# A two-model kernel on eight cores: norm factors of the last two stages taken once per token, turned and spread by matrix products, and the unread products of the last head pair resized

## The chip, the cores and the metric

The kernel runs on all 8 cores of one Trainium2 chip. Every core runs the same program on its own data and no core talks to another. The metric is the device time in microseconds (us) of the slowest core. TensorE is written PE (its weight loads PEld), VectorE DVE, ScalarE ACT, GpSimd POOL, and the queue that starts the transfers SP.

## The reference, cut to what matters

Two models follow each other on four sequences of 512 tokens with 128 channels: a gated delta-rule layer with 16 heads, then two layers of windowed attention with a feed-forward part. All of it is float32. What the change touches is the head norm at the end of the first model, the root-mean-square norm ahead of its feed-forward part, a plain layer norm, and the layer norm inside each attention layer:

```python
y = y * jax.lax.rsqrt(jnp.mean(y * y, axis=-1, keepdims=True) + EPS) * head_norm_w
y = x + y @ out_w * gate
y2 = rmsnorm(y, ff_norm_w)
y = y + jax.nn.silu(y2 @ ff_w1) * (y2 @ ff_w3) @ ff_w2
...
x = x + o @ wo
h = shift_token(x)
mu = h.mean(-1, keepdims=True)
var = h.var(-1, keepdims=True)
h = (h - mu) / jnp.sqrt(var + 1e-05) * lg + lb
h = h @ w1 + b1
a, g = jnp.split(h, 2, axis=-1)
h = a * jax.nn.gelu(g, approximate=False)
x = x + h @ w2 + b2
```

A norm factor is one number for a token. Channels lie on the partitions here, so a token is a column.

## The kernel before

Two cores share a sequence. Each holds 512 columns, of which the last 384 (`TF`, three blocks of 128, `NCF` = 3) are carried through the later stages. The order of all work on every engine is written out by hand, and semaphores join the engines.

Stage A norms and convolves the input. Stage B walks the eight head pairs; one pair is prepared while the chain of the pair before is walked. The last pair has nothing to be prepared behind it and is walked by a short chain between PE, DVE and ACT after the loop. It ends in `sum_y`, `rms`, `invert_y`, the scaling to `yn`, `turn_y` (three transposes), `copy_yT` and `project`. `add_out(LP)` adds the pair before. Between them PE runs `keep_busy`: products that nobody reads. Stage C (`stage_c`) is the feed-forward part of the first model and the plain layer norm. Stage D (`stage_d`) is the two attention layers.

In stages C and D the 384 columns go in two groups (`GROUPS`), 256 and 128 wide. A norm goes like this: ACT squares, PE multiplies the squares by `mean_w` (128x128, all 1/128), which leaves the mean on all 128 partitions, ACT takes the root of it at full size (`sd`), DVE the reciprocal at full size (`rs`), and DVE multiplies. `centred` is the product with I - 1/128, `variance` the mean of its squares, both in PSUM. In stage D `shifted_sum` makes the sum ahead of the norm, `layer_norm` the norm, `hidden` the products with `w1` (for each group first the gelu half, then the other), `gate_hidden` their joining and `last_product` the one with `w2`. Every DVE operation named here stands in one in-order queue, as does everything on PE and ACT.

A float32 product is issued as two matmuls with a weight load each; rows of the trace count both, rows of the order count the product once.

## Time and profile before

| | us |
|---|---|
| three runs | 412.86, 412.96, 414.38 (median 412.96) |
| the profiled execution's own time | 412.78 |
| its span on the slowest core (core 1) | 411.0 |
| spans of the eight cores | 407.8 to 411.0 |
| PE busy on core 1 | 366.1 (89%) |
| DVE busy | 275.6 (67%) |
| ACT busy | 164.9 (40%) |
| POOL busy | 158.1 (38%) |

The span runs from the first to the last instruction of a core; 1.8 us lie around it. All times below are us from the start of core 1's span unless another core is named. The last pair is walked from about 259 to 282, stage C runs from 282.5 to 302.5, the two attention layers from there to the end. A busy PE says little here, since the unread products count as busy. The granted clock is printed as a share of 2.4 GHz, so 0.50 is 1.2 GHz.

### The profile page before, as it was taken

What the parts mean: (1) busy time and instruction counts of PE and PEld (TensorE: products, weight loads), DVE (VectorE), ACT (ScalarE), POOL (GpSimd) and SP (SyncE); (2) the same over time, 40 slices, a digit from 0 to 9 for tenths busy, and PEclk for the clock granted to TensorE, in tenths of its full rate; (3) what the DMA queues carried; (4) which work ended last, traced back from release to release, by engine and by line L of the source; (5) the groups of instructions that cost most, each with busy time, mean ns of one, the idle gap of its engine ahead of it and who ended that gap; (6) DMA issues with size and microseconds to landing.
All of it is one profiled execution on the core that took longest, in us unless ns stands there. A gap on an engine that the chain in (4) does not pass through costs nothing. (4 is left out here: it accounts for less than half of the span.)

```text
span 411.0 us, 15236 instructions; the slowest of 8 cores (407.8 to 411.0 us)
## 1 busy us (share of the span) xinstructions
PE 366.1 (89%) x6586; PEld 278.3 (68%) x6586; DVE 275.6 (67%) x570; ACT 164.9 (40%) x342; POOL 158.1 (38%) x229
## 2 busy tenths in 40 slices
PE   2769989989999999999999899899997789987895
PEld 1346868868878878779679588754845675556754
DVE  4348687886985986977977875545368644595543
ACT  3532534335235245253343223222424473544733
POOL 0518576695384293484464563102012000111020
PEclk9987999999999999999999999869999899998999
DMA  6886000000000000000000000000001010010100
GB/s 175 235 247 177 5 3 3 3 4 3 3 3 5 3 4 3 2 3 5 2 3 5 3 3 3 3 2 0 2 0 26 2 28 2 1 28 0 28 2 19
DMA packets 8726, 10.76 MB, mean 26 GB/s; under 512 B 1194, under 2 KB 6740, under 8 KB 8660
## 3 DMA queue, kind: packets, MB, share of 16 engines
q1 hardware_dynamic: 8660, 9.79, 8.8%
q8 instruction: 52, 0.85, 0.8%
q14 instruction: 14, 0.11, 0.1%
HBM read 8.53 MB, written 0.20 MB: 21 GB/s over the span
## 5 line engine op out<-in xcount | busy, mean ns | idle before, releaser
L471 PE MATMUL b_wk<-b_td,b_em 64*64 64x64 f32 x1280 | 46.7, 220 | 4.1 <-DVE b_em L1022 3.7
L851 ACT ACTIVATE b_ysb<-b_wk 128x512 f32<-128x512 f32 x40 | 23.9, 597 | 58.8 <-PE b_wk L471 58.8
L471 PEld LDWEIGHTS b_wk<-b_td,b_em 64*64 64x64 f32 x1280 | 41.6, 135 | 7.1 <-DVE b_em L1022 5.9
L1299 POOL TENSOR_TENSOR b_mt<-b_mt,b_em 128x192 f32<-128x192 f32 x48 | 39.5, 823 | 15.4 <-DVE b_em L1022 15.2
L454 PE MATMUL b_lv<-b_kq,b_kr 64*64 64x64 f32 x1536 | 37.2, 227 | 3.4 <-issue 2.4
L1313 POOL TENSOR_TENSOR b_kr<-b_kr,b_tot 128x256 f32<-128x256 f32 x40 | 26.8, 671 | 30.4 <-PE b_lv L454 30.4
L488 PE MATMUL b_wk<-b_ysb,b_tT 64*64 64x64 f32 x1024 | 38.2, 221 | 0.0
L2082 POOL TENSOR_TENSOR d_qx<-d_qx,d_qc 128x512 f32<-128x512 f32 x6 | 7.6, 1271 | 78.7 <-DVE d_qx L1936 78.7
L454 PEld LDWEIGHTS b_lv<-b_kq,b_kr 64*64 64x64 f32 x1536 | 30.4, 136 | 9.3 <-issue 5.6
L488 PEld LDWEIGHTS b_wk<-b_ysb,b_tT 64*64 64x64 f32 x1024 | 33.8, 134 | 1.8 <-ACT b_ysb L851 0.8
L1022 DVE TENSOR_TENSOR b_em<-b_lv,w_masks 128x512 f32<-128x512 f32 x48 | 32.5, 677 | 3.1 <-PE b_lv L454 2.8
L847 ACT ACTIVATE b_us<-b_cu 64x128 f32<-64x128 f32 x56 | 15.0, 268 | 44.6 <-PE b_cu L412 44.2
L1037 DVE TENSOR_TENSOR b_kq<-b_kq,b_tot 128x512 f32<-128x512 f32 x40 | 32.0, 800 | 0.2
L1064 DVE TENSOR_TENSOR b_td<-b_td,b_wk 128x256 f32<-128x256 f32 x32 | 13.3, 416 | 16.7 <-PE b_wk L488 16.7
L412 PEld LDWEIGHTS b_cu<-b_xsb,b_tT 64*64 64x64 f32 x196 | 15.0, 134 | 13.0 <-DVE b_xsb L1011 13.0
L1000 DVE SCALAR_TENSOR_TENSOR b_st<-b_st,b_totc,b_cu 128x64 f32<-128x64 f32 x42 | 11.3, 270 | 18.1 <-PE b_cu L424 17.4
L1052 DVE STREAM_TRANSPOSE b_tT<-b_td 128x512 f32<-128x512 f32 x32 | 22.7, 710 | 0.8
L398 PE MATMUL b_xo<-b_st,b_kq 64*128 64x64 f32 x196 | 21.5, 296 | 0.1
L1860 ACT ACTIVATE d_ex<-d_pb,d_low,d_rn 128x128 f32<-128x128 f32 x48 | 17.4, 470 | 10.4 <-DVE d_low L1962 10.4
L412 PE MATMUL b_cu<-b_xsb,b_tT 64*64 64x64 f32 x196 | 20.7, 225 | 0.9 <-DVE b_xsb L1011 0.5
L424 PE MATMUL b_cu<-b_us,b_kh 64*64 64x64 f32 x196 | 18.5, 235 | 1.6 <-ACT b_us L847 1.6
L1313 POOL TENSOR_TENSOR b_kr<-b_kr,b_al 128x256 f32<-128x256 f32 x8 | 6.7, 841 | 33.0 <-PE b_lv L454 33.0
(302 smaller groups left out, 859.1 us busy)
## 6 DMA issues: line engine op xcount, KB each, us to landing
w_wqkv<-in_wqkv_dram SPq DMA_DIRECT2D x2, 768.0 KB
d_vs<-d_vs SPq DMA_DIRECT2D x8, 130.0 KB, 2.3
w_ff<-in_ff_w_dram SPq DMA_DIRECT2D x3, 256.0 KB, 4.0
w_w<-in_w_dram SPq DMA_DIRECT2D x2, 341.0 KB
w_wv<-in_v_w_dram SPq DMA_DIRECT2D x1, 512.0 KB, 4.8
w_wo<-in_out_w_dram SPq DMA_DIRECT2D x1, 512.0 KB, 10.5
w_awo<-in_wo_dram SPq DMA_DIRECT2D x2, 256.0 KB
w_wqka<-in_k_w_dram SPq DMA_DIRECT2D x1, 448.0 KB, 6.4
```

Source lines behind the costliest of these rows:

```text
L398: mm = nc.tensor.matmul(xo[:, h, s * Q:(s + 1) * Q], kq[p][rows(h), s * C:(s + 1) * C], st[rows(h), :], start=True, stop=True)
L412: mm = nc.tensor.matmul(cu[r, h * DK:(h + 1) * DK], tT[p % 2][r, h, cols(c)], rhs, start=True, stop=True)
L424: mm = nc.tensor.matmul(cu[rows(h), P:P + DK], kh[p % 2][r, c, rows(h)], us[r, h, :], start=True, stop=True)
L454: mm = nc.tensor.matmul(out, kr2[b % 2][rows(h), c * C + q * Q:c * C + (q + 1) * Q], halves(w, c * 2 * C + 3 * q * Q, n, True, Q, [(1 - 2 ...
L471: mm = nc.tensor.matmul(wk[r, h, cols(c)], em[r, e_slot(l, h), cols(c)], td[b % 2][r, h, cols(c)], start=True, stop=True)
L488: mm = nc.tensor.matmul(wk[r, h, cols(c)], t, y, start=True, stop=True)
L851: nc.scalar.activation(ysb[:, :, :], wk[:, :, 0:TC], ACT.Copy).then_inc(y_copy.sem, 1)
L1022: nc.vector.tensor_tensor(halves(em, e_slot(l, 0) * TC, n, True, TC, [TC, 4]), view(lv, 0, [[256, 4], [n, 128 // n], [1, n]]), view(masks, ...
L1037: nc.vector.tensor_tensor(v, v, first_products(l, n), ALU.mult).then_inc(kq_up.sem, 1)
L1052: nc.vector.transpose(tT[b % 2][:, :, :].rearrange("p h n -> p (h n)"), td[b % 2][:, :, :].rearrange("p h n -> p (h n)")).then_inc(tT_up.s ...
L1299: nc.gpsimd.tensor_tensor(v, v, halves(em, (e_slot(l, 0) + 1) * TC + Q, n, True, TC - Q, [2 * TC, 2]), ALU.add).then_inc(mt_up.sem, 1)
L1313: nc.gpsimd.tensor_tensor(v, v, second_products(l, n), ALU.mult).then_inc(kr_up.sem, 1)
```

## The change

There are five edits.

- One unread product of 256 columns is added behind `last_times`, and of the four of 512 columns between `project(LP)` and `turn_y(HP)` two are taken out.
- On DVE `sum_y(HP)` goes ahead of `add_out(LP)`, and the product of the sum so far with the gate goes behind the scaling to `yn`.
- In stage C both norms, and in stage D the layer norm of each layer, take their factors once per token. `token_sums` makes each block of 128 tokens the stationary operand and one column of `mean_w` the moving one, so a mean lands on its token's partition, in one column per block. Root and reciprocal then work on one to three columns in a new tile `factors`. `spread` puts a factor column, read with step 0 as 128 columns, as the stationary operand against the identity, which gives every partition the row of factors in PSUM. Each `spread` waits for the reciprocal (`r_ms`, `r_var`), and the scaling on DVE waits for the `spread`.
- The centred values are copied to SBUF ahead of the factors (`cs`, `kept`), in stage D already multiplied by `lg`; the sum with `lb` is gone. In its place `w1` times `lb` is added to `b1`: twelve products of one column at the start of stage C (`folded_mm`) and four small sums on DVE (`folded`).
- The unread products of stages C and D are cut: 1, 4 and 6 of 512 columns become none, two of 256, and 256 + 128 + 256; the three of 512 in each layer norm are gone. In stage D `shifted_sum` of the second group goes ahead of the scaling of the first, and the second `spread` goes behind the first three products with `w1`.

```diff
             last_times(1)
+            keep_busy(wk[:, 0, TC:], TC)
...
-            keep_busy(spare, T, 4)
+            keep_busy(spare, T, 2)
...
+            sum_y(HP)
             add_out(LP)
-            sum_y(HP)
-            dve.wait_ge(acc_done.sem, acc_done.at(0, LP))
-            nc.vector.tensor_tensor(part, so_far, gate, ALU.mult).then_inc(gated, 1)
             invert_y(HP)
...
+            dve.wait_ge(acc_done.sem, acc_done.at(0, LP))
+            nc.vector.tensor_tensor(part, so_far, gate, ALU.mult).then_inc(gated, 1)
             dve.wait_ge(gated, 1)
...
+def token_sums(nc, out, sq, mean_w, g):
+
+    for j, c in enumerate(blocks(g)):
+        mm = nc.tensor.matmul(out[:, j:j + 1], sq[:, c * C:(c + 1) * C], mean_w[:, 0:1], start=True, stop=True)
+    return mm
+
+
+def spread(nc, out, factors, at, ident, g):
+
+    for j, c in enumerate(blocks(g)):
+        mm = nc.tensor.matmul(out[:, j * C:(j + 1) * C], view(factors, at + c, [[0, P]]), ident[:, :], start=True, stop=True)
+    return mm
...
         pe.wait_ge(wts["c_in"], 16 * wts["c_loads"])
-        keep_busy(1)
+        pe.wait_ge(wts["d_in"], 16 * wts["d_loads"])
+        for layer, lw in enumerate(wts["layers"]):
+            for half in range(2):
+                for m in range(3):
+                    at = layer * 6 + half * 3 + m
+                    mm = nc.tensor.matmul(pb[0:HM[m], 6, at:at + 1], lw["w1"][:, half, m * P:m * P + HM[m]], lw["lb"][:, 0:1],
+                                          start=True, stop=True)
+        mm.then_inc(folded_mm, 1)
         pe.wait_ge(sq_ms.sem, 1)
-        for g, t in enumerate(GROUPS):
-            nc.tensor.matmul(mean_square(g), mean_w[:, :], sq[:, t], start=True, stop=True).then_inc(ms_mm.sem, 1)
-        keep_busy(4)
+        for g in range(2):
+            mm = token_sums(nc, pb[:, 0, 4 * g:4 * g + 4], sq, mean_w, g)
+        mm.then_inc(ms_mm.sem, 2)
+        keep_busy(256)
+        pe.wait_ge(r_ms.sem, 1)
+        for g in range(2):
+            spread(nc, mean_square(g), factors, R_MS, ident, g).then_inc(ms_spread.sem, 1)
+        keep_busy(256)
...
             pe.wait_ge(sq_var.sem, g + 1)
-            nc.tensor.matmul(variance(g), mean_w[:, :], sq[:, t], start=True, stop=True).then_inc(var_mm.sem, 1)
-        keep_busy(6)
+            token_sums(nc, variance(g), sq, mean_w, g).then_inc(var_mm.sem, 1)
+            keep_busy(256 if g == 0 else 128)
+            pe.wait_ge(r_var.sem, g + 1)
+            spread(nc, variance(g), factors, R_VAR, ident, g).then_inc(var_spread.sem, 1)
+        keep_busy(256)
...
+                def keep_centred(layer, g):
+                    lg, = weights(layer, "lg")
+                    dve.wait_ge(sq_var.sem, at(sq_var, layer, g + 1))
+                    nc.vector.tensor_scalar(cs[:, GROUPS[g]], centred(g), lg[:, 0:1], None, ALU.mult).then_inc(kept.sem, 1)
...
                 def layer_norm(layer, g):
...
+                    dve.wait_ge(kept.sem, at(kept, layer, g + 1))
+                    dve.wait_ge(var_spread.sem, at(var_spread, layer, g + 1))
+                    nc.vector.tensor_tensor(hn[:, GROUPS[g]], cs[:, GROUPS[g]], variance(g), ALU.mult).then_inc(scaled.sem, 1)
```

PE at the end of stage C, from the means of the centred squares to the first two blocks' products with the attention weights; d_ex are the squares and d_pb is PSUM. Before:

```order
L1494 MATMUL d_pb<-xT,d_centre 128x256
L1494 MATMUL d_pb<-xT,d_centre 128x128
L1497 MATMUL d_pb<-d_ex,mean_w 128x256
L1497 MATMUL d_pb<-d_ex,mean_w 128x128
L1467 MATMUL d_pb<-hT,ident 128x512 x6
L1631 MATMUL d_pb<-w_wqkv,d_hs 128x512 x4
```

PE at the same place in the changed kernel, where L1446 is `token_sums`, L1453 `spread` and L1488 the unread products:

```order
L1529 MATMUL d_pb<-xT,d_centre 128x256
L1529 MATMUL d_pb<-xT,d_centre 128x128
L1446 MATMUL d_pb<-mean_w,d_ex 128x1 x2
L1488 MATMUL d_pb<-hT,ident 128x256
L1453 MATMUL d_pb<-ident,d_factors 128x128 x2
L1446 MATMUL d_pb<-mean_w,d_ex 128x1
L1488 MATMUL d_pb<-hT,ident 128x128
L1453 MATMUL d_pb<-ident,d_factors 128x128
L1488 MATMUL d_pb<-hT,ident 128x256
L1680 MATMUL d_pb<-w_wqkv,d_hs 128x512 x4
```

Six unread products of 512 columns have become 640 columns in three, and two waits for DVE's reciprocal now stand inside PE's own queue.

PE at a layer norm of stage D, before; d_x is the sum ahead of the norm, d_sq its centred squares, w_awo the attention's output weights, w_w the first feed-forward weights:

```order
L1758 MATMUL d_pb<-d_x,d_centre 128x256
L1762 MATMUL d_pb<-d_sq,mean_w 128x256
L1752 MATMUL d_pb<-d_oT,w_awo 64x129 x8
L1813 MATMUL d_pb<-hT,ident 128x512 x3
L1758 MATMUL d_pb<-d_x,d_centre 128x128
L1762 MATMUL d_pb<-d_sq,mean_w 128x128
L1770 MATMUL d_pb<-d_hn,w_w 128x256 x2
L1770 MATMUL d_pb<-d_hn,w_w 85x256
```

PE at the same layer norm in the changed kernel:

```order
L1807 MATMUL d_pb<-d_x,d_centre 128x256
L1446 MATMUL d_pb<-mean_w,d_sq 128x1 x2
L1801 MATMUL d_pb<-d_oT,w_awo 64x129 x8
L1453 MATMUL d_pb<-ident,d_factors 128x128 x2
L1807 MATMUL d_pb<-d_x,d_centre 128x128
L1446 MATMUL d_pb<-mean_w,d_sq 128x1
L1823 MATMUL d_pb<-d_hn,w_w 128x256 x2
L1823 MATMUL d_pb<-d_hn,w_w 85x256
L1453 MATMUL d_pb<-ident,d_factors 128x128
```

The three unread products are gone, the first `spread` stands where they stood, and the second stands behind the first three products with `w1`.

DVE at the same layer norm, before:

```order
L1988 TENSOR_TENSOR d_x<-d_hs,d_pb 128x256
L1994 RECIPROCAL d_rs<-d_sd 128x256
L1996 TENSOR_TENSOR d_xr<-d_pb,d_rs 128x256
L1998 TENSOR_SCALAR d_hn<-d_xr,w_columns 128x256
L1988 TENSOR_TENSOR d_x<-d_hs,d_pb 128x129
L1994 RECIPROCAL d_rs<-d_sd 128x128
L1996 TENSOR_TENSOR d_xr<-d_pb,d_rs 128x128
L1998 TENSOR_SCALAR d_hn<-d_xr,w_columns 128x128
```

DVE in the changed kernel:

```order
L2043 TENSOR_TENSOR d_x<-d_hs,d_pb 128x256
L2048 TENSOR_SCALAR d_cs<-d_pb,w_columns 128x256
L2053 RECIPROCAL d_factors<-d_factors 128x2
L2043 TENSOR_TENSOR d_x<-d_hs,d_pb 128x129
L2059 TENSOR_TENSOR d_hn<-d_cs,d_pb 128x256
L2048 TENSOR_SCALAR d_cs<-d_pb,w_columns 128x128
L2053 RECIPROCAL d_factors<-d_factors 128x1
L2059 TENSOR_TENSOR d_hn<-d_cs,d_pb 128x128
```

The second group's sum has moved from behind three full-size operations of the first group to behind one full-size and one two-column operation.

## Rows read from the trace of the kernel before

**Rows 1.** Spans and mean granted clock of two of the eight cores.

```profile
core 1: 411.0 us, clock 0.971
core 3: 407.8 us, clock 0.987
```

**Rows 2.** Chain that ended last, core 1: start, length, engine, tile, line, count.

```profile
284.26 3.44 PE d_pb L1467 x8
287.69 5.24 PE d_pb L1479 x32
...
296.48 0.92 PE d_pb L1497 x4
297.40 5.15 PE d_pb L1467 x12
...
315.02 2.05 PE d_pb L1651 x16
...
317.51 1.08 PE d_pb L1685 x32
...
321.36 2.97 PE d_pb L1651 x16
324.33 1.76 PE d_pb L1685 x32
...
342.35 0.70 PE d_pb L1762 x2
...
344.08 2.77 PE d_pb L1813 x6
...
347.93 3.92 PE d_pb L1770 x24
```

**Rows 3.** Instructions in order of time, PE, core 1: start, length, then the operation.

```profile
15.81 1.86 PE L770 MATMUL b_cu<-w_columns,hT 128*128 128x16 f32 x8 [2.67 <-PEq L165]
17.60 2.07 PE L772 MATMUL b_xo<-b_g,w_columns 64*128 64x512 f32 x2
...
24.69 0.52 PE L537 MATMUL b_pj<-w_columns,b_qk 128*64 128x2 f32 x12
...
273.92 3.89 PE L578 MATMUL b_pj<-hT,ident 128*128 128x512 f32 x8
277.65 0.49 PE L567 MATMUL b_lv<-ident,b_yn 128*128 128x128 f32 x3
```

**Rows 4.** Instructions in order of time, DVE, core 1.

```profile
274.63 0.55 DVE L1069 TENSOR_REDUCE b_yss<-b_ysq 128x6 f32<-128x384 f32 x1
...
275.56 0.18 DVE L1075 RECIPROCAL b_yr<-b_ysd 128x6 f32<-128x6 f32 x1
275.78 0.56 DVE L1263 TENSOR_TENSOR b_yn<-b_yt,b_yr 128x384 f32<-128x384 f32 x1
...
299.50 0.42 DVE L1544 TENSOR_TENSOR d_hs<-d_pb,d_ex 64x256 f32<-64x256 f32 x1
...
343.59 1.75 DVE L1994 RECIPROCAL d_rs<-d_sd 128x256 f32<-128x256 f32 x1 [2.47 <-ACT d_sd L1881]
...
346.17 0.28 DVE L1988 TENSOR_TENSOR d_x<-d_hs,d_pb 128x129 f32<-128x129 f32 x1
```

**Rows 5.** Instructions in order of time, ACT, core 1.

```profile
273.17 0.52 ACT L970 ACTIVATE b_ysq<-b_yt 128x384 f32<-128x384 f32 x1 [2.09 <-DVE b_yt L987]
275.22 0.30 ACT L855 ACTIVATE b_ysd<-b_yss,rms_eps 128x6 f32<-128x6 f32 x1 [1.52 <-DVE b_yss L1069]
...
343.09 0.47 ACT L1881 ACTIVATE d_sd<-d_pb,ln_eps 128x256 f32<-128x256 f32 x1 [0.79 <-PE d_pb L1762]
...
348.35 1.28 ACT L1888 ACT_TABLE_LOAD   x1
```

**Rows 6.** Stretches: length, busy time of each engine (count), then the granted clock.

```profile
264.50:271.00 6.50, 5.67 (x100) 4.57 (x96) 1.88 (x10) 1.79 (x7) 0.83 (x1) 0.50 0.01 3
271.00:274.50 3.50, 3.50 (x9) 1.88 (x9) 1.37 (x3) 0.60 (x2) 0.00 (x0) 0.50 0.00 0
```

More of the change, by code:

```diff
@@ L1435, in group_part, with blocks, stage_c @@
     return pb[:, bank, slot * n:(slot + 1) * n + more]
-def stage_c(nc, ctx, keep, wts, pb, room, centre, early, hs, shifted):
+def blocks(g):
+    return range(GROUPS[g].start // C, GROUPS[g].stop // C)
+def token_sums(nc, out, sq, mean_w, g):
[6 more added lines that the diff above has]
+    return mm
+def stage_c(nc, ctx, keep, wts, pb, room, centre, early, hs, shifted, factors, b1n, folded, folded_mm):
     sig = lambda n, per=1: Signal(ctx, nc, "c_" + n, per)
@@ L1444, in stage_c @@
     ffn_w, w1, w3, w2 = (wts[k] for k in ("ffn_w", "ff1", "ff3", "ff2"))
-    sq, sd, rs = (view(room[0], i * TF, [[1, TF]]) for i in range(3))
+    sq, cs = (view(room[0], i * TF, [[1, TF]]) for i in range(2))
+    ident = keep["ident"]
     y2, y_skip = (view(room[1], i * TF, [[1, TF]]) for i in range(2))
@@ L1514, in scalar @@
             act.wait_ge(var_mm.sem, g + 1)
-            act.wait_ge(r_ms.sem, g + 1)
-            nc.scalar.activation(sd[:, t], variance(g), ACT.Sqrt, bias=keep["ln_eps"][:, :]).then_inc(sd_var.sem, 1)
+            own = blocks(g)
+            nc.scalar.activation(factors[:, SD_VAR + own.start:SD_VAR + own.stop], variance(g)[:, 0:len(own)], ACT.Sqrt,
+                                 bias=keep["ln_eps"][:, :]).then_inc(sd_var.sem, 1)
     def vector(dve):
@@ L1761, in mean_square, with spread_factors @@
                     pe.wait_ge(sq_var.sem, at(sq_var, layer, g + 1))
-                    nc.tensor.matmul(variance(g), mean_w[:, :], sq1[:, GROUPS[g]], start=True, stop=True).then_inc(var_mm.sem, 1)
+                    token_sums(nc, variance(g), sq1, mean_w, g).then_inc(var_mm.sem, 1)
+                def spread_factors(layer, g):
+                    pe.wait_ge(r_var.sem, at(r_var, layer, g + 1))
+                    spread(nc, variance(g), factors, R_LN, ident, g).then_inc(var_spread.sem, 1)
                 def hidden(layer, g, half):
@@ L1811, in _ @@
                     project_out(layer, 1)
-                    for _ in range(3):
-                        nc.tensor.matmul(pb[:, 3, :], ident[:, :], keep["hT"][:, 0, :], start=True, stop=True)
+                    spread_factors(layer, 0)
                     subtract_mean(layer, 1)
                     mean_square(layer, 1)
-                    for g in range(2):
-                        hidden(layer, g, 1)
-                        hidden(layer, g, 0)
+                    hidden(layer, 0, 1)
+                    spread_factors(layer, 1)
+                    hidden(layer, 0, 0)
+                    hidden(layer, 1, 1)
+                    hidden(layer, 1, 0)
                     last_product(layer, 0)
@@ L1880, in deviation @@
                     act.wait_ge(var_mm.sem, at(var_mm, layer, g + 1))
-                    nc.scalar.activation(sd[:, GROUPS[g]], variance(g), ACT.Sqrt, bias=keep["ln_eps"][:, :]).then_inc(sd_var.sem, 1)
+                    own = blocks(g)
+                    nc.scalar.activation(factors[:, SD_LN + own.start:SD_LN + own.stop], variance(g)[:, 0:len(own)], ACT.Sqrt,
+                                         bias=keep["ln_eps"][:, :]).then_inc(sd_var.sem, 1)
                 def gelu(layer, g):
-                    b1, = weights(layer, "b1")
                     act.wait_ge(g_mm.sem, at(g_mm, layer, g + 1))
@@ L1887, in gelu @@
                         n = HM[m]
[L1888 removed]
+                        nc.scalar.activation(gl[0:n, m, GROUPS[g]], hid_g(g, m)[0:n], ACT.Gelu, bias=b1n[0:n, layer, 1, m:m + 1]).then_inc(gelu_done.sem, 1)
                 run_c[1](act)
```

78 lines of the change are left out of this document (46 added, 32 removed).

## The prediction

> **What bounds the kernel now.** I read the spans of the cores first, then the chain that ended last, then each engine in order of time around the three places of the change. Core 1 is the slowest [rows 1]; its profiled execution took 412.78 us, 0.18 under the median of the runs, and all sums are made against 412.78. From stage C on, the chain hardly leaves PE or DVE, and four of its pieces are unread products: 3.44 us before the first feed-forward product, 5.15 us before the attention projections, and 2.77 us in each of the two layer norms [rows 2]; of these the first layer's row stands there. A fifth piece lies in the last pair: four products of 512 columns from 273.92 hold the transposes of `turn_y` until 277.65, although `yn` was ready at 275.78 + 0.56 = 276.34 [rows 3, 4]. So PE's filler ends last at all five places, and what counts is how far DVE's own path lies behind it. That path holds the full-size reciprocal: 1.75 us for 256 columns in stage D, the same form as in stage C, where on six columns one takes 0.18 [rows 4]. I read each term as the new time at which PE can go on.
>
> **The last pair.** At 2.4 GHz an unread product of 512 columns costs 5.15 / 6 = 0.86 us [rows 2]. Without two of them PE is through with filler at 277.65 - 1.72 = 275.93. `yn` comes sooner too: the squares end at 273.17 + 0.52 = 273.69 [rows 5], and the sum over them, now ahead of `add_out`, starts there and not at 274.63 [rows 4]; 0.94 us of gain, so `yn` is ready at 275.40. PE decides: -1.72 us. Where the clock had not fallen, `yn` would decide and the gain would be about 1.2. The gate product now behind `yn` is read only by the last sums, three us later, and costs nothing; if that cover were gone it would cost 0.55. The added product of 256 columns (0.43 us) stands before the next base product, which DVE takes up only after it has copied a full bank of the same products, so most of it should lie under that copy. I charge 0.07, near the covered end; the ends are 0 and 0.43. Term: **-1.65**.
>
> **Stage C, first norm.** The 12 one-column products are 24 weight loads in PE's queue ahead of the sums. No row has this form. The nearest from below is the two-column product with 64-wide weights: 12 in 0.52 us, less about 0.2 of latency, 0.03 each; for 128 columns twice that, 0.06. The nearest from above at 2.4 GHz are the turns of 128 columns, 16 in 2.05 us, 0.12 each with the latency taken off [rows 2, 3]. Another row is dearer: eight 16-column matmuls with 128-wide weights took 1.86 us, 0.21 each [rows 3]. I take 0.107, half of 0.21, because a product of 512 columns right behind it took 2.07 us, latency included [rows 3], twice its later 0.86 and more, so that PE stood at the lower level there. Eight of the 24 are 85 wide, 0.07. That is 16 x 0.107 + 8 x 0.07 = 2.3 us from 282.5, to 284.8. Three sums, six loads: 0.64, and 0.2 of latency: 285.6. Two small roots 0.45 (one of six columns is 0.30 [rows 5]), reciprocal 0.18 with the hops 0.25, so `spread` starts at 286.3; two products of 128 columns and latency 0.6, then the scaling 0.5: the first feed-forward product starts at about 287.5, against 287.69 where the filler had let it [rows 2]. The two saved reciprocals (2.7 us) are paid back to the twelve products and to the hops. Term: **0**, from -1.4 (0.06 for a load) to +0.5 (0.12). The four small DVE sums lie under the feed-forward products, 5.24 us of PE work.
>
> The Trainium skill says, in TensorE: Matmul & The Clock Gate, section LDWEIGHTS (loading the stationary operand), that a weight load takes its number of columns divided by 1.2 GHz, whatever the contraction. That speaks against this edit, since a one-column product pays for 128 columns; by it the fold is 2.3 us, by the 0.21 us row it would be 4.5.
>
> **Stage C, second norm.** The squares of the first group are there at 296.48 [rows 2]. Now: two sums with latency to 297.1 (PE frees at 296.9), root 0.25, reciprocal 0.18 with hops: `r_var` at 297.6; DVE's two copies lie before that. PE waits there with its 0.43 filler done at 297.35. `spread` 0.43 + 0.2: 298.25. Two scalings of 0.42 [rows 4]: 299.15. Meanwhile PE sums the second group, but its reciprocal stands behind those scalings on DVE, so the second `spread` starts at 299.35, ends at 299.56, and the last filler at 300.0. The projections start at 300.0 in place of 297.40 + 5.15 = 302.55 [rows 2]; they need the first group only. Queued behind the waiting `spread` is nothing but these projections. Term: **-2.5**, ends -2.9 and -1.7 (loads at 0.21 at the three places on the path and slower hops).
>
> **Stage D, each layer norm.** The first group's squares are there at 342.35 [rows 2]. Sums take 0.43 and the output projection of the second group, which lay between 343.05 and 344.08, now 342.8 to 343.8. Root (0.28, against 0.47 at full size [rows 5]) and reciprocal are done at 343.5, under it. DVE is then free for the second group's sum at 344.0, where before it stood behind reciprocal and two products until 346.17 [rows 4]. `spread` 343.8 to 344.25; DVE scales the first group by 344.9. PE goes centre 344.35, ACT squares by 345.05, one sum by 345.3, and then the products with `w1` start: 345.3 against 347.93 [rows 2], -2.6. The second `spread` is put into them, +0.21, and they stay PE's to the end. The gelu table load (1.28 us [rows 5]) follows the second root: 345.75 to 347.05; the first gelu input is there at 346.8 and the gate waits for the second half of the products at 348.2, so it stays hidden; with that cover gone it would cost 0.3. Term: -2.35 a layer, **-4.7** for both, ends -5.4 and -3.2.
>
> **The sum.** -1.65 + 0 - 2.5 - 4.7 = -8.85; 412.78 - 8.85 = 403.9. I forecast 404.1, a little above, for small waits that I see nothing of.
>
> **Rivals.**
> *The clock falls in a new gap.* On core 1 the clock stood at 0.50 from 264.5 to 274.5 [rows 6], and after a wait for DVE from 318.59 to 321.36, 16 turns took 2.97 us and 32 scores 1.76, where the first took 2.05 and 1.08 [rows 2]: 1.6 us for one fall. The change takes out just the filler that bridged such waits, and fills the start of stage C with products of one column. One more fall on the slowest core gives 404.1 + 1.6 = 405.7, two 407.3. Against it: PE's own waits in the new order are 0.5 us or less each. The skill's page on the clock gate (section HAM oscillation) says that pauses between bursts of products bring the clock down and that the next burst starts slow; by that rule, the trace agrees.
> *The clock stays up.* The added product fills the last pair's stretch, or the shorter layers place their waits otherwise. Core 3 has no low stretch in the last pair and ended 3.2 us earlier [rows 1]. That would give 404.1 - 3 = 401.1. Against it: one product of 0.43 us is little, and the slowest of eight cores counts.
> *Loads are as dear as 0.21 us at full clock.* Then the twelve products cost 2.2 more, the sums and spreads of stage C 1.2, of stage D 0.4 each: +4.2, 408.3. The turns at 0.12 speak against it.
> *Nothing gained.* The filler only stood where DVE's path ended anyway. Then 412 to 413.5. The distances above (276.34 against 277.65) speak against it.
> *Slower.* The clock falls at the start of stage C and is not given back before the attention. Feed-forward products 5.24, the second ones, centring and projections, together about 12.8 us of PE work, last twice as long: 404.1 + 12.8 = 416.9. It decides from 11 us of such work on, when the time passes 415. Against it: in the last pair the clock came back after a stretch in which PE was never idle (3.50 of 3.50 [rows 6]), and these products leave PE as little idle.
>
> **How the numbers follow.** The forecast (402.5 to 405.2) gets 0.48, one or two falls (405.2 to 408) 0.26, clock up (399.5 to 402.5) 0.13, dear loads 0.07, nothing gained 0.03, slower 0.03. The likeliest case's own range is 402.5 to 405.2; 400.5 to 408.3 leaves out about 0.15. A change of 0.5% (2.06 us) is about what a measurement of this kernel tells from none: faster 0.94, same 0.03, slower 0.03.
>
> **What the profile will show.** Right: `turn_y` (three transposes) starts 1.6 earlier relative to the start of `last_times`; about 2.3 us of one-column products at the start of stage C; the first feed-forward product 5.0 us after the stage's start, as now (5.2); the projections 17.5 after it (now 20.0); the products with `w1` 3.0 after the first group's squares (now 5.6). Wrong: one-column products at 4 us or more, PE idle ahead of the second `spread` of stage C beyond 1 us, a granted clock of 0.50 between stage C's start and its projections, or products with `w1` that wait for DVE's scaling.

## The result and the profile after

| | before | after |
|---|---|---|
| executions on the first chip | 412.86, 412.96, 413.03, 414.38 | 406.20, 408.24 |
| ratio, 95% interval | | 0.986 (0.982 to 0.990) |
| executions on a second chip | ten, 410.35 to 414.17 | 408.68, 408.96, 409.21, 409.29, 409.72 |
| ratio there | | 0.991 (0.988 to 0.995) |
| mean of the eight cores' spans | 409.05 on the first (the profiled execution), 408.4 on the second | 402.3 on the first (402.6 in the profiled execution), 403.8 on the second |

Executions in which one die ran at a lower granted clock than the other are left out, here (two of four, one of six) and in all tables below. The change is faster by 1.4% in the first sample and 0.9% in the second: 407.1 or 409.2 us on the scale of 412.96, against a forecast of 404.1 and a range of 400.5 to 408.3. So the sign was right and the size was 0.66 and 0.42 of what was forecast; the first sample lies in the range, the second just above it.

The cores of the profiled execution of the changed kernel, whose own time is 408.24 us:

```profile
core 0: 406.5 us, clock 0.960
...
core 5: 399.7 us, clock 0.977
```

Before, the cores lay within 3.2 us [rows 1]; now they lie within 6.8. Between the two profiled executions the mean fell by 6.4, the slowest core by 4.5. All stretches of work are compared by the same PE landmarks below (first instruction of one piece to first of the next). Both columns are of cores on which the clock did not fall in that stretch.

| PE stretch, us | before | after, undisturbed | change | forecast |
|---|---|---|---|---|
| `last_times` to `turn_y(LP)` | 9.39 | 9.71 | +0.32 | +0.07 |
| on to `turn_y(HP)` | 6.16 | 4.99 | -1.17 | -1.2 |
| on to stage C's first product | 4.86 | 5.06 | +0.20 | 0 |
| on to the first feed-forward product | 5.02 | 5.20 | +0.18 | 0 |
| feed-forward part, to the centring | 7.86 | 7.96 | +0.10 | 0 |
| second norm, to the projections | 7.00 | 4.95 | -2.05 | -2.5 |
| layer norm, output projection to `w1` (each) | 9.02 | 6.73 | -2.29 | -2.6 |
| products with `w1` (each) | 4.01 | 4.32 | +0.31 | +0.21 |
| sum with both layers (forecast: -2.35 each) | | | **-6.4** | -8.3 |

PE on the slowest core after (core 0), in order of time, from the last pair's scaling to the attention projections. Its clock had fallen in the last pair, as on core 1 before [rows 3].

```profile
275.76 3.22 PE L578 MATMUL b_pj<-hT,ident 128*128 128x512 f32 x4
278.82 0.49 PE L567 MATMUL b_lv<-ident,b_yn 128*128 128x128 f32 x3
...
283.83 2.52 PE L1496 MATMUL d_pb<-w_columns,w_w 128*128 128x1 f32 x24 [0.45 <-PEq L298]
286.21 0.81 PE L1446 MATMUL d_pb<-mean_w,d_ex 128*128 128x1 f32 x6
286.88 0.68 PE L1488 MATMUL d_pb<-hT,ident 128*128 128x256 f32 x2
287.73 0.93 PE L1453 MATMUL d_pb<-ident,d_factors 128*128 128x128 f32 x6 [0.17 <-DVE d_factors L1564]
...
289.17 6.86 PE L1514 MATMUL d_pb<-d_on,w_ff 128*128 128x256 f32 x32
...
299.58 0.61 PE L1446 MATMUL d_pb<-mean_w,d_ex 128*128 128x1 f32 x4
...
300.74 0.71 PE L1453 MATMUL d_pb<-ident,d_factors 128*128 128x128 f32 x4
...
302.68 0.49 PE L1453 MATMUL d_pb<-ident,d_factors 128*128 128x128 f32 x2 [0.78 <-DVE d_factors L1588]
...
303.43 1.02 PE L1680 MATMUL d_pb<-w_wqkv,d_hs 128*128 128x512 f32 x2
```

Two things are to be seen. The twelve one-column products (x24) take 2.52 us, close to the 2.3 of the sum. And the feed-forward products behind them take 6.86 us where in the same view they take 5.50 on core 1 of this execution, whose clock stayed, and took 5.40 before, with PE never idle: this is the clock. The granted clock of two other cores in stage C, core 1 and then core 4 (stretch: length, busy time of PE, its weight loads, DVE, ACT, POOL, then the granted clock):

```profile
280.80:283.20 2.40, 2.40 (x21) 2.06 (x20) 0.00 (x0) 0.42 (x3) 0.67 (x4) 1.00 0.00 0
283.20:286.20 3.00, 2.82 (x16) 2.29 (x16) 1.19 (x7) 1.59 (x2) 0.00 (x0) 1.00 0.02 5
```

```profile
280.80:283.20 2.40, 2.40 (x18) 2.40 (x18) 0.08 (x2) 0.00 (x0) 0.87 (x10) 0.66 0.00 0
283.20:286.20 3.00, 3.00 (x12) 2.63 (x13) 0.35 (x2) 1.70 (x3) 0.00 (x0) 0.50 0.00 0
286.20:291.50 5.30, 5.30 (x23) 4.51 (x22) 1.62 (x8) 1.20 (x2) 0.00 (x0) 0.79 0.01 3
```

Core 1 keeps 2.4 GHz; on core 4 the clock falls to 0.50 (1.2 GHz) while the one-column products run, though PE is busy 2.40 of 2.40 us. It fell in this norm or in the feed-forward part behind it on seven of eight cores, and cost 1.2 to 2.7 us on each. Before, it fell there on none. In the last pair it is the other way: it fell on six cores before and on two after.

PE in the first layer norm of stage D, core 0 after:

```profile
343.39 0.61 PE L1446 MATMUL d_pb<-mean_w,d_sq 128*128 128x1 f32 x4 [0.47 <-ACT d_sq L1931]
343.93 1.10 PE L1801 MATMUL d_pb<-d_oT,w_awo 128*64 128x129 f32 x16
344.96 0.71 PE L1453 MATMUL d_pb<-ident,d_factors 128*128 128x128 f32 x4
345.50 0.41 PE L1807 MATMUL d_pb<-d_x,d_centre 128*128 128x128 f32 x2
346.28 0.38 PE L1446 MATMUL d_pb<-mean_w,d_sq 128*128 128x1 f32 x2 [0.37 <-ACT d_sq L1931]
346.52 1.54 PE L1823 MATMUL d_pb<-d_hn,w_w 128*128 128x256 f32 x6
347.90 0.39 PE L1453 MATMUL d_pb<-ident,d_factors 128*128 128x128 f32 x2
```

and DVE in the same stretch:

```profile
344.33 0.17 DVE L2053 RECIPROCAL d_factors<-d_factors 128x2 f32<-128x2 f32 x1 [0.47 <-ACT d_factors L1936]
345.08 0.29 DVE L2043 TENSOR_TENSOR d_x<-d_hs,d_pb 128x129 f32<-128x129 f32 x1 [0.58 <-PE d_pb L1801]
345.77 0.42 DVE L2059 TENSOR_TENSOR d_hn<-d_cs,d_pb 128x256 f32<-128x256 f32 x1 [0.41 <-PE d_pb L1453]
```

The reciprocal of 1.75 us [rows 4] is now 0.17, PE runs without unread products and waits 0.84 us in all. The products with `w1` start 3.1 us after the sums over the first squares; before it was 5.4 on core 1 (342.35 to 347.76):

```profile
347.76 4.08 PE L1770 MATMUL d_pb<-d_hn,w_w 128*128 128x256 f32 x24
```

### The profile page after: what moved, and what is told of

The parts are those of the page before. It is cut to its first block and busy times, and to the rows that moved or that the text cites. A ratio compares the mean times of both kernels' runs of the same rounds, so it can differ in the third digit from the quotient of the medians.

```text
span 406.5 us, 15307 instructions; the slowest of 8 cores (399.7 to 406.5 us)
## 1 busy us (share of the span) xinstructions
PE 359.0 (88%) x6616; PEld 278.5 (69%) x6616; DVE 267.6 (66%) x575; ACT 164.1 (40%) x342; POOL 158.1 (39%) x229
## 5 line engine op out<-in xcount | busy, mean ns | idle before, releaser
L488 PE MATMUL b_wk<-b_ysb,b_tT 64*64 64x64 f32 x1024 | 39.1, 224 | 0.0
L488 PEld LDWEIGHTS b_wk<-b_ysb,b_tT 64*64 64x64 f32 x1024 | 34.7, 137 | 1.8 <-ACT b_ysb L852 0.8
L1001 DVE SCALAR_TENSOR_TENSOR b_st<-b_st,b_totc,b_cu 128x64 f32<-128x64 f32 x42 | 11.3, 270 | 18.1 <-PE b_cu L424 17.4
```

The lines of the kernel that those rows point to most:

```text
L488: mm = nc.tensor.matmul(wk[r, h, cols(c)], t, y, start=True, stop=True)
```

## The experiments

A summary first. The time is the median, "ratio" is against the kernel before on the same chip. "Cores" is how much the mean of the eight spans lies under that of before on the same chip (for the change, under that of the profiled execution of before), a steadier figure, since it isn't decided by which core meets most low clocks or begins late. The last columns count, in one profiled execution each, cores whose clock fell in the last pair, in stage C's first norm or feed-forward part, in its second norm, and attentions out of 16 (two on each core).

| kernel | time | ratio (interval) | cores | pair | C 1 | C 2 | att. |
|---|---|---|---|---|---|---|---|
| before | | | | 6 | 0 | 0 | 4 |
| the change | 407.2 | 0.986 (0.982-0.990) | -6.7 | 2 | 7 | 0 | 4 |
| filler in place of the twelve | 405.9 | 0.985 (0.983-0.988) | -6.4 | 4 | 0 | 1 | 8 |
| twelve left out | 404.9 | 0.983 (0.980-0.986) | -7.6 | 1 | 1 | 0 | 9 |
| last pair alone | 411.5 | 0.996 (0.994-0.999) | -0.9 | 3 | 0 | 0 | 10 |
| pair + shorter filler | 412.2 | 0.998 (0.995-1.001) | -0.4 | 0 | 0 | 0 | 7 |
| no added product | 406.8 | 0.983 (0.981-0.986) | -6.0 | 5 | 8 | 0 | 3 |
| twelve moved | 407.8 | 0.985 (0.981-0.988) | -7.3 | 3 | 2 | 5 | 9 |
| order alone | 412.7 | 0.997 (0.994-0.999) | -0.7 | 7 | 0 | 0 | 11 |
| moved, shorter end of B | 405.8 | 0.981 (0.977-0.986) | -6.9 | 4 | 3 | 5 | 6 |
| `lb` on DVE | 406.6 | 0.986 (0.981-0.990) | -7.6 | 5 | 3 | 3 | 3 |
| the change again | 409.2 | 0.991 (0.988-0.995) | -4.6 | 3 | 8 | 0 | 5 |
| twelve mixed in | 406.9 | 0.987 (0.983-0.990) | -5.0 | 4 | 0 | 3 | 7 |
| mixed, shorter end of B | 407.9 | 0.988 (0.984-0.992) | -5.4 | 1 | 3 | 4 | 6 |

**1. Is it the one-column products that bring the clock down?** In one kernel full-width products of about the same length stand in their place, in another nothing. Both leave `w1` times `lb` out of the result and serve for timing alone; `lb` is not zero in this input, other than the two expectations say.

```diff
-        for layer, lw in enumerate(wts["layers"]):
...
-        mm.then_inc(folded_mm, 1)
+        keep_busy(512)
+        keep_busy(512)
+        keep_busy(384)
```

> The changed kernel with the twelve one-column products at the start of stage C left out and unread full-width products of the same length (512 + 512 + 384 columns, 2.35 us) in their place; the bias is copied, so w1 times lb is left out (lb is zero in this input). My theory is that the one-column products are what brings the clock down there: seven of eight cores of the changed kernel fell to 0.50 in stage C. By it at most one or two of eight cores fall between the start of stage C and the second norm, the first feed-forward product starts 5.2 us after the stage's start on all others, the feed-forward part takes 7.9 to 8.0, and the slowest core gains 1 to 3 us on the changed kernel (0.975 to 0.98 of before). Rival: the waits for the reciprocal and the cut fillers bring it down, not the one-column form. Then five or more cores still fall and the time stays at 0.985.

> The changed kernel with the twelve one-column products left out and nothing in their place; the bias is copied, so w1 times lb is left out (lb is zero in this input). The token sums then wait only for ACT's squares, 0.55 us after the stage's start, in place of 2.4: the first feed-forward product starts 3.4 us after the start, in place of 5.2. If the one-column products bring the clock down, fewer cores fall (three or less) and the ratio comes to 0.97 or below. If the pauses do it, PE now has more of them and five or more cores fall; then 0.98.

The filled one on core 0, PE in order of time and then its granted clock from 281 on:

```profile
280.82 2.60 PE L1488 MATMUL d_pb<-hT,ident 128*128 128x512 f32 x6 [0.45 <-PEq L298]
...
284.70 0.93 PE L1453 MATMUL d_pb<-ident,d_factors 128*128 128x128 f32 x6 [0.17 <-DVE d_factors L1560]
```

```profile
281.00:284.00 3.00, 3.00 (x13) 1.78 (x13) 0.93 (x3) 0.18 (x1) 1.77 (x11) 1.00 0.00 0
284.00:287.00 3.00, 2.83 (x15) 2.00 (x16) 1.20 (x7) 1.70 (x3) 0.00 (x0) 1.00 0.00 0
```

The same length, the same waits of PE behind it (0.17 us), and the clock stays at 1.00: the first norm took 5.16 and the feed-forward part 7.96 on all eight cores. So in this norm neither the waits of the new order nor the short sums and spreads are the cause, but the run of one-column products: with it the clock fell here on 23 of 24 cores (7, 8 and 8 in three kernels' executions). With nothing in their place, on core 1:

```profile
276.10 2.74 PE L578 MATMUL b_pj<-hT,ident 128*128 128x512 f32 x6
279.79 0.80 PE L1446 MATMUL d_pb<-mean_w,d_ex 128*128 128x1 f32 x6 [0.95 <-ACT d_ex L1532]
```

PE waits 0.95 us for the squares, and the first feed-forward product comes 5.57 + 2.80 = 8.37 us after `turn_y(HP)`, in place of 5.06 + 5.20 = 10.26. The twelve products therefore cost 1.9 us on the path even at full clock, and 3.1 to 4.6 with the fall.

The counts came as expected, the times did not: 0.985 where 0.975 to 0.980 was expected, and 0.983 where it was 0.970 or less. In the filled kernel the clock fell on four cores in the last pair and in eight attentions, where the change has two and four, and over the mean of the cores it lies no lower than the change's first sample. So the cause of the fall in this norm is shown; that the whole kernel is faster without it is not.

**2. The parts that don't need per-token factors.** First the last pair alone, the rest as before. Then that, with fillers of stage C cut from 4 and 6 products to 3 and 3 and those of the layer norm left out, and the factors at full size.

```diff
-        keep_busy(4)
+        keep_busy(3)
...
-        keep_busy(6)
+        keep_busy(3)
```

> The kernel before with the last pair's part of the change alone (one 256-column filler added, four of 512 made two, squares summed first, gate behind the norm). From the trace of the changed kernel: 0.32 us lost before the first transposes, 1.2 gained behind them where the clock stays up, 0.9 net, and 3 more on cores where the fall of before does not come. If the added filler keeps the clock up in the last pair, six or more cores show no fall there and the ratio is 0.990 to 0.993. If it was chance which cores fall (rival), four to six of eight still do, and the ratio is 0.996.

> The kernel before with the last pair's edits and with its fillers cut only (stage C 4 to 3 and 6 to 3 products of 512 columns, layer norm 3 to 0); roots and reciprocals stay at full size and in their old order. Theory: in stage C's second norm the filler alone ended last, so the same 2.0 us come without the per-token factors (5.0 from centring to the projections, changed 4.95, before 7.0); in the first norm 4.2 from the start to the first feed-forward product (changed 5.2, before 5.0); in the layer norm only 0.4 of the 2.3 come, since DVE's order holds the second group (8.6, changed 6.7, before 9.0). No fall of the clock in stage C. Ratio about 0.984. Rival: the factors are what the gain is made of: then 7.0 - 0.3 in the second norm and 0.992.

The last pair gave what the table above says (9.70, then 4.99 on five cores and 7.17 to 7.49 on three), and 0.9 us over all cores. Its ratio, 0.996, is that of the rival; 0.990 to 0.993 was expected. The second kernel is the surprise. Its second norm takes 5.05 us without any per-token factor, where the change takes 4.95, and its first norm 4.40, where the change takes 5.20. PE of core 3, from the centring to the projections, which now wait for DVE's full-size path and no more for filler:

```profile
292.90 1.03 PE L1495 MATMUL d_pb<-xT,d_centre 128*128 128x256 f32 x4
...
297.96 3.70 PE L1632 MATMUL d_pb<-w_wqkv,d_hs 128*128 128x512 f32 x8 [0.47 <-DVE d_hs L1546]
```

Its layer norms are another matter. PE of core 0 in layer 2, then the granted clock from 388 on:

```profile
391.70 0.80 PE L1759 MATMUL d_pb<-d_x,d_centre 128*128 128x128 f32 x2 [2.42 <-DVE d_x L1987]
392.87 0.79 PE L1763 MATMUL d_pb<-d_sq,mean_w 128*128 128x128 f32 x2 [0.37 <-ACT d_sq L1876]
393.45 6.46 PE L1771 MATMUL d_pb<-d_hn,w_w 128*128 128x256 f32 x24
```

```profile
388.00:392.00 4.00, 1.58 (x19) 1.16 (x18) 2.79 (x4) 0.47 (x1) 0.27 (x1) 0.93 0.02 4
392.00:396.00 4.00, 3.63 (x10) 2.67 (x10) 1.59 (x3) 1.93 (x3) 0.62 (x2) 0.50 0.00 0
```

Where the three unread products stood, PE idles 2.42 us for DVE; then the clock is at 0.50 and the products with `w1`, 4.08 us before in the same view, take 6.46. That happened on six cores in layer 1 and on all eight in layer 2. On the two cores of layer 1 whose clock stayed the norm took 8.93 us, 0.09 less than before (8.6 was expected). So in stage D the fillers ended where DVE's path did, as the prediction had it, and taking them out alone gives nothing: the ratio is 0.998, where 0.984 was expected. The Trainium skill says, in TensorE: Matmul & The Clock Gate, section HAM oscillation, that pauses between bursts bring the clock down and the next burst starts slow; these rows agree with it.

**3. Order alone in stage D.** The second group's sum goes ahead of the scaling of the first, and the three fillers become one; the factors stay at full size.

```diff
-                    for _ in range(3):
-                        nc.tensor.matmul(pb[:, 3, :], ...)
+                    nc.tensor.matmul(pb[:, 3, :], ...)
...
                     nc.vector.reciprocal(rs[:, t], sd[:, t]).then_inc(r_var.sem, 1)
+                    if g == 0:
+                        shifted_sum(layer, 1)
```

> The kernel before with one edit in stage D: the second group's sum stands on DVE behind the first group's full-size reciprocal, ahead of its two scaling operations, and the three fillers of each layer norm are one. Factors stay at full size. It splits the 2.29 us that each layer norm gained (9.02 to 6.73). By order alone the sum is made at 345.4 and not 346.2 (in the times of before), the first group is scaled by 346.6, and the products with w1 start after 8.0 to 8.3: 0.8 to 1.0 of the 2.29; the rest, 1.3 or more, needs the small reciprocal. Rival: order brings all of it, 7.0 or less. If PE's longer waits bring the clock down, the products themselves go from 4.0 to 5 or more, as without any filler.

DVE of core 0:

```profile
345.70 1.75 DVE L1993 RECIPROCAL d_rs<-d_sd 128x256 f32<-128x256 f32 x1 [2.47 <-ACT d_sd L1880]
347.37 0.23 DVE L1987 TENSOR_TENSOR d_x<-d_hs,d_pb 128x129 f32<-128x129 f32 x1
```

Each layer norm takes 7.98 us on all cores in place of 9.02, with no low clock in it. So 1.04 of the 2.29 us is order, and the other 1.25 needs the small reciprocal, behind which the sum still stands here. Over the mean of the cores only 0.7 of the 2.1 us for both layers is to be seen; the clock fell in eleven attentions, against four before.

**4. The added product of the last pair.**

```diff
-            keep_busy(wk[:, 0, TC:], TC)
```

> The changed kernel without the added 256-column filler behind the last head pair's solve. It cost 0.32 us in every core of four kernels that have it (9.70 in place of 9.39 from the solve to the first transposes), not the 0.07 that I charged. Theory: it earns that back by keeping the clock up: without it five or more of eight cores fall in the last pair again (6 of 8 before, 10 of 40 in five profiles with it), at 2.2 to 2.5 us each, and the time is 0 to 2 us above the changed kernel. Rival: the fall there is decided by where the wait happens to lie, and one or two fall as with it; then the kernel is 0.3 us faster, which no ratio can show.

The stretch behind `last_times` takes 9.39 or 9.40 where the clock stays, in place of 9.71. The product costs 0.32 us and isn't hidden. Without it the clock fell in the last pair on five cores; in the eleven executions of kernels that have it, on 0 to 5, 2.7 in the mean; with the old order and four fillers on six and seven. The counts differ so much from one execution to the next that this is a leaning, not a proof, and the time without the product is not told from the change's.

**5. The twelve products elsewhere.** They are moved into the three waits of stage C's second norm, in place of its fillers; and the same with the end of stage B one unread product shorter.

```diff
-            keep_busy(256 if g == 0 else 128)
+            if g == 0:
+                fold(0, 0)
+            else:
+                fold(0, 1)
+                fold(1, 0)
...
-        keep_busy(256)
+        fold(1, 1).then_inc(folded_mm, 1)
```

> The changed kernel with its twelve one-column products moved from the start of stage C into the three places of the second norm where it has fillers (3, 6 and 3 products for 256, 128 and 256 columns), before the wait for DVE's reciprocal. Nothing is left out. Theory: at the start they cost 1.85 us of path and bring the clock down on seven of eight cores; in the second norm they lie under ACT and DVE. Start of stage C to the first feed-forward product as without them (8.4 from the last transposes, changed 10.3), feed-forward 7.96, second norm 4.95 to 5.4, and at most three falls in the second norm. Ratio 0.978 to 0.983. Rival: one-column products bring the clock down wherever they stand; then five or more cores fall in the second norm or the projections behind it (seen as 5.6 and 10.1 in place of 4.95 and 9.07), and the ratio is 0.985 or more.

> As the kernel with the one-column products moved, and of the three fillers of 512 columns that end the last pair two are left. PE ends them 1.4 us after DVE's last sum, so the stage C starts by PE's filler; one less brings 0.86, two in all would bring DVE to the end of the path. Start of stage C 0.8 to 0.86 us earlier after the last transposes, nothing else moves, ratio 0.976 to 0.981. Rival: with less filler the clock falls between the stages, seen as more than three cores below full clock before the feed-forward part; then no gain.

PE of core 4 in the second norm of the first of them, then its granted clock from 296 on:

```profile
296.71 2.03 PE L1497 MATMUL d_pb<-w_columns,w_w 128*128 128x1 f32 x12
298.60 0.77 PE L1453 MATMUL d_pb<-ident,d_factors 128*128 128x128 f32 x2
299.17 1.14 PE L1497 MATMUL d_pb<-w_columns,w_w 128*128 128x1 f32 x6
300.17 5.56 PE L1684 MATMUL d_pb<-w_wqkv,d_hs 128*128 128x512 f32 x8
```

```profile
296.00:300.00 4.00, 4.00 (x26) 3.98 (x26) 1.49 (x5) 0.26 (x1) 0.00 (x0) 0.64 0.00 0
300.00:304.00 4.00, 4.00 (x8) 1.93 (x8) 0.45 (x5) 0.03 (x1) 0.00 (x0) 0.50 0.00 0
```

On undisturbed cores the move works: first norm 2.80, second 5.02, the twelve products for 0.16 us in all (5.02 + 9.16 up to the turns of q, against 4.95 + 9.07). But on five of eight cores the clock falls there, again with PE busy 4.00 of 4.00, and costs 2.7 to 3.3 us (norm 6.0 to 6.5, next stretch 10.95 in place of 9.16). This is what the rival said, its ratio of 0.985 too. The same count stands in the second kernel. The products are not the only cause at this place: in the kernels that have none of them there, and no run of them ahead of the first norm either, the clock fell here on 11 of 40 cores, at 1.7 us each. Cutting the end of stage B by one product of 512 columns gives 0.86 (4.71 in place of 5.57) where the clock stays.

**6. One-column products between full ones, and none at all.** The four last kernels ran on one chip. In one, each of the twelve stands behind a product of the feed-forward part. In another none is made, and DVE adds `lb` as before; this one has the shorter end of stage B too. The third is the change again; the fourth is the mixed one with the shorter end of stage B.

```diff
                     mm = nc.tensor.matmul(group_part(pb, banks[i], g, slot), w[:, m, :], ...)
+                    if i == 2:
+                        fold_one()
```

```diff
-                    nc.vector.tensor_tensor(hn[:, GROUPS[g]], cs[:, GROUPS[g]], variance(g), ALU.mult)
+                    nc.vector.tensor_tensor(cs[:, GROUPS[g]], cs[:, GROUPS[g]], variance(g), ALU.mult)
+                    nc.vector.tensor_scalar(hn[:, GROUPS[g]], cs[:, GROUPS[g]], lb[:, 0:1], None, ALU.add)
```

> The changed kernel again, so that its mean and the count of cores with a low clock in stage C's first norm come from a second sample beside the other versions. Theory: low clock in the first norm or the feed-forward part on six to eight cores, ratio to before 0.983 to 0.989. Rival (it was chance on one execution): two cores or fewer.

> The same twelve one-column products as in the changed kernel, but each stands between two full products of the feed-forward part (eight behind its 128-column products, four behind 256-column ones). Theory (a run of nothing but one-column products brings the clock down; the same work among full products does not): the first norm as without them (5.6 + 2.8 us), the feed-forward part 2.3 us longer, no low clock on seven or eight cores; an undisturbed core takes what the changed kernel takes, 0 to +0.4 us, and the slowest core about 1 to 2 us less than the changed kernel's. Rival (any such product counts against the clock, wherever it stands): the feed-forward part at 9.5 us or more beyond its 7.96 and 1.00 granted on few cores. Second rival (between full products the loads of the one-column ones are hidden): the feed-forward part grows by under 1 us, and the time drops below 404.

> As the one with the twelve products among the feed-forward products, and one of the three unread products of 512 columns at the end of stage B is gone. Everything is computed. Theory: stage C's first product 4.7 us after the last of stage B in place of 5.57, so 0.3 us less than with the changed kernel's start at 5.0; no low clock at the start of stage C; 0.5 to 1 us faster than the longer one. Rival: the shorter end lets the clock fall in the first norm (3.7 us in place of 2.8) on half the cores, as it did on three with the products moved to the second norm, and the gain is lost on the slowest core.

> The changed kernel without the twelve one-column products; the sum with lb is made again on DVE, behind the scaling (one more operation of 256 columns, about 0.3 us, in the first group of each layer norm), and one of the three unread products of 512 columns at the end of stage B is gone. Everything is computed. Theory (the twelve products are the dear edit): stage C's first product 4.7 us after the last one of stage B, the first feed-forward product 2.8 later, no low clock in stage C on seven or eight cores, layer norm 7.1 in place of 6.73 us; sum against the changed kernel -0.3 - 2.4 + 0.7 = -2.0 on an undisturbed core, and 1.2 to 2.7 more where its clock fell: 404 to 405.5. Rival (the low clock belongs to the short norms themselves, whatever stands in them): stage C's second norm falls on several cores, as with the products moved, and the time stays at 406 or more.

The change again: the clock fell in the first norm or feed-forward part on eight of eight cores, and the ratio came out a little above what was expected. Mixed, it fell in the feed-forward part on none. PE of core 1 there:

```profile
288.61 0.24 PE L1497 MATMUL d_pb<-w_columns,w_w 128*85 128x1 f32 x2
288.72 0.47 PE L1515 MATMUL d_pb<-d_on,w_ff 128*128 128x128 f32 x2
289.02 0.28 PE L1497 MATMUL d_pb<-w_columns,w_w 128*128 128x1 f32 x2
```

The part takes 10.49 us in place of 7.96, so the twelve cost 2.53 us, 0.21 each, or 0.105 for a load: a full product beside them hides nothing of their loads. By the Trainium skill's rule for weight loads (TensorE: Matmul & The Clock Gate, section LDWEIGHTS (loading the stationary operand)) the 24 loads are estimated at 2.3 us; the trace agrees to a tenth (2.53). So the same twelve products, on the same engine, bring the clock down in a row of their own and leave it alone between wide ones. The time is 2.3 us under the change's (406.9 against 409.2), a little more than was expected, although an undisturbed core takes 0.64 us longer (5.57 + 2.80 + 10.49 against 5.06 + 5.20 + 7.96). Not expected were falls in the second norm, three cores here and three with `lb` on DVE, where the filled and the emptied kernel had one and none. The shorter end of stage B gave nothing (407.9): in all three kernels that have it the clock fell in the first norm on three cores, as the rival said, and in those with nothing or wide products at that place and the old end on none to two.

The kernel with `lb` on DVE computes everything and beats both: 404.8 to 409.3 us, median 406.6, against 409.2 for the change and 413.7 for before on that chip. On the mean of the cores it is 2.9 us under the change. Its layer norm takes 6.85 us, only 0.12 more than 6.73: in the change the scaling ended at 345.77 + 0.42 = 346.19, and PE came to the products with `w1` at 346.52, so that most of the added operation fits between. It was expected at 404 to 405.5, and its rival is what came: falls in the second norm (three cores), and 406 or more. Three more cores fell in the first norm and five in the last pair; which of these the slowest core owes its time to was not separated. It differs from the change in two edits at once, so their shares are known from the stretches alone. The kernel with the products moved and a shorter end has the lowest ratio (0.981), on another chip; the two intervals overlap and they were not run side by side.

## Why the prediction was right in its direction and wrong in its size

**The last pair, forecast -1.65.** The resizing came as worked out: 1.17 us where the clock stays (1.2 forecast), and 1.7 to 2.0 where it fell in both (9.21 to 7.15 or 7.50; 1.72 forecast). The added product was mis-sized: charged 0.07, measured 0.32, near the other end. A further 0.2 us ahead of stage C's first product was in no term. Of it, about 0.15 is the longer idle at the start of the stage (0.45 against 0.30 us); it is there in the filled kernel too, and not in the two of experiment 2, which keep the stage's old start (4.92). What in the new start makes it was not tried.

**Stage C, first norm, forecast 0.** This is the step that failed, and the largest single term of the miss from the last pair on: 1.8 us on the slowest core (14.66 from the stage's start to the centring, 12.88 before), 1.5 of them the fall of the clock. The cost of the twelve products was right (2.3 forecast, 2.5 measured), and the first feed-forward product stood 5.2 us behind the stage's start where 5.0 was forecast. But the sum took it for granted that PE at work is PE at full clock. Runs of one-column products bring the clock to 0.50: on seven, eight and eight cores of eight with them, on none with full-width filler of the same length, on one with nothing. That adds 1.2 to 2.7 us, 1.5 in the middle. The prediction named this place in its first rival and gave it 0.26, with 405.2 to 408, where the first sample (407.1) lies; the second (409.2) lies above it. It also gave a clock of 0.50 between the stage's start and its projections as a sign of being wrong, and that sign came. But what it held against the rival, that PE's waits were short, was beside the point, since waits were not the cause. Its rival "slower" had the same start with a fall that lasts 12.8 us; the clock in fact was back on core 4 within the stretch from 286.2 to 291.5 (0.79), still in the feed-forward part.

**Stage C, second norm, forecast -2.5.** Measured -2.05. The projections stood 19.6 us behind the stage's start on core 0 and 18.1 on core 1, where 17.5 was forecast. The second `spread` waits 0.78 us for DVE, less than the 0.9 that the sum's own times imply. DVE of core 0 shows what it waits for:

```profile
300.51 0.17 DVE L1588 RECIPROCAL d_factors<-d_factors 128x2 f32<-128x2 f32 x1 [0.34 <-ACT d_factors L1554]
301.56 0.41 DVE L1591 TENSOR_TENSOR d_hs<-d_ex,d_pb 64x256 f32<-64x256 f32 x1 [0.87 <-PE d_pb L1453]
...
302.46 0.17 DVE L1588 RECIPROCAL d_factors<-d_factors 128x1 f32<-128x1 f32 x1
```

The one-column reciprocal stands behind two scalings, which wait 0.87 us for the first `spread`. From the sums to the projections it took 3.85 us in place of 3.52: 0.17 more from the first `spread` to the scaling, 0.1 more from the second to the projections, the rest in small hops. A further 0.17 us was never there to be gained. The chain of [rows 2] dates a piece from the end of the one before it, and products overlap; the projections began not at 302.55 but, on core 1 before, here:

```profile
302.38 3.60 PE L1631 MATMUL d_pb<-w_wqkv,d_hs 128*128 128x512 f32 x8
```

And the per-token factors, which the prediction took for the means, were hardly needed: half the filler with full-size factors gives 5.05 against 4.95. Here the filler was simply longer than DVE's path, so per-token factors earned 0.1 us.

**Stage D, forecast -2.35 a layer.** Measured -2.29 + 0.31 = -1.98. The mechanism was right, and here the factors are needed (1.25 us of it; order gave 1.04). The terms were each a little large: the start of the products with `w1` by 0.3, of which 0.17 is again the chain's date (347.93 against 347.76 above), the second `spread` among them 0.31 in place of 0.21. The gelu table load stayed hidden: it ends at 348.25, and the gate waits for the products until 349.62.

**From terms to the slowest core.** The terms come to -6.4 us on undisturbed cores against -8.3 with the forecast's own numbers, which is 1.9 us of the miss (0.25 + 0.20 + 0.28 + 0.45 + 2 x 0.37). Over the mean of the cores the fall in stage C takes back 1.5, and fewer falls in the last pair give 1.8. The mean so moved by 6.4 us between the two profiled executions, and by 4.6 in the second sample.

The slowest core moved by 4.5 us between the profiled executions, and the largest part of what it lacks lies ahead of everything that was changed. The first product of `last_times`, on core 1 before and then on core 0 after:

```profile
258.69 1.96 PE L696 MATMUL b_lv<-b_kq,b_tT 64*64 64x128 f32 x32
```

```profile
261.61 1.96 PE L696 MATMUL b_lv<-b_kq,b_tT 64*64 64x128 f32 x32
```

From there to the end core 1 took 152.3 us before and core 0 takes 144.8 after: 7.5 us less, where -8.85 was forecast. These 7.5 are -1.75 in the last pair (a fall in both), +0.15 up to stage C and +1.8 on to the centring, -2.05 in the second norm, twice -1.97 in the layers, and -1.6 for one attention fall in place of two, which no term had. The 2.9 us ahead of it arise in the first pairs of stage B, where PE of core 0 stands still within one run of products and the trace shows nothing that it waits for:

```profile
39.75 0.38 PE L454 MATMUL b_lv<-b_kq,b_kr 64*64 64x64 f32 x4 [2.04 <-issue]
```

The last pair begins between 258.7 and 261.3 us on the eight cores before, and between 258.5 and 263.0 after; the mean is 260.2 and 260.4. So this part of the miss is chance, of where the slowest core happens to begin, and says nothing on the change; what holds PE up there was not tried. It is luck of the same kind, the other way, that the slowest core lost one attention fall.

## What to carry to other kernels

A product with few moving columns costs the weight load of its 128 columns (0.21 us here), and a run of twelve of them lowered TensorE's clock on 23 of 24 cores, with no gap: put such products between wide ones, or give the work to an engine that waits anyway. Before working on what hides behind a filler, first cut the filler to its path and see what is left: here that alone gave all of one norm's gain, and in the next it brought the clock down. On eight cores judge terms by the same stretch on all cores and by the mean of their spans, since the slowest core is picked by where its clock falls and by how late it comes to the changed part. And take a time before and a time after from the same view.

## What the runs showed of the hardware that was not expected

- PE at 2.40 of 2.40 us busy lost its clock (core 4: 0.66, then 0.50), while full-width products of the same length held it at 1.00. Busy time in the profile is no sign of a safe clock.
- Where the clock falls is not a matter of one place: the kernel with nothing in place of the twelve had one fall in stage C but nine in the 16 attentions, and that with the last pair alone ten, against four before, though no instruction of the attention had changed. Why the attention falls more often in one than in another wasn't settled; each costs 1.3 to 1.7 us.
- A reciprocal of three columns takes 0.17 us and one of 256 takes 1.75, about 6.2 ns for each further column. A two-tensor operation goes from 0.29 us for 129 columns to 0.42 for 256, 1.0 ns a column. The reciprocal is the DVE operation for which a narrow form pays most.
